# Graph attention on one core: all high halves of a tile before its low halves, a projection moved in the fill, and rounding and masking reordered at the layer change

### What does this kernel compute?

```python
def _gat_layer(x, W, adj):
    proj = x @ W
    Wh, Ws = jnp.split(proj, 2, axis=-1)
    scores = Wh @ Ws.T
    a = jax.nn.softmax(scores, axis=-1) * adj
    out = a @ Wh
    out = out + x
    return jax.nn.leaky_relu(out, 0.01)

def reference(x, adj, W):          # x 2048x256, adj 2048x2048, W 2x256x512
    y = x
    for l in range(2):
        y = _gat_layer(y, W[l], adj)
    return layernorm(x + y)        # over the last axis, without gain or bias
```

### What was edited?

`weigh` runs the 16 highs of all four groups first, then the 16 lows. The semaphore that told that a group of probabilities was used becomes two, one for highs and one for lows, so a high group's buffer comes free when its highs are through, and GpSimd and the last tile's VectorE step wait for the lows. The eighth projection (`project(l, 7)`) stands ahead of the third scores instead of behind them, and the rounding and the rest that belong to projections 5 to 7 and to the second layer's query matrix are placed differently on ScalarE and VectorE. At the layer change VectorE transposes tile 14 ahead of masking tile 15, ScalarE rounds tile 14 ahead of issuing the moves of tile 15, and the last transposition of the next layer's input, with its rounding, comes one projection earlier.

```diff
@@ -130,7 +130,8 @@
         last_transposed = sem("last_transposed")
         last_hi_ready = sem("last_hi_ready")
         last_split = sem("last_split")
-        probsT_used = sem("probsT_used")
+        highs_used = sem("highs_used")
+        lows_used = sem("lows_used")
         pv_lo_ready = sem("pv_lo_ready")
         pv_rest_ready = sem("pv_rest_ready")
         pv_sum_ready = sem("pv_sum_ready")
@@ -272,7 +273,10 @@
                                         ALU.subtract).then_inc(yT_split, 1)
 
             def split_probsT(l, t, j):
-                pool.wait_ge(probsT_hi_ready, C * (l * T + t) + j + 1)
+                g = l * T + t
+                pool.wait_ge(probsT_hi_ready, C * g + j + 1)
+                if not (isinstance(t, int) and g == 0):
+                    pool.wait_ge(lows_used, C * (g - 1) + j + 1)
                 nc.gpsimd.tensor_tensor(probsT_lo[:, j, :], probsT[:, j, :], probsT_hi[:, j, :].bitcast(F32),
                                         ALU.subtract).then_inc(probsT_split, 1)
 
@@ -338,7 +342,11 @@
                 step(l, T - 2, 0)
                 step(l, T - 1, 1, split_next=False)
                 if l < L - 1:
-                    step(l, T, 0, split_next=False)
+                    split_probsT(l, T - 2, 0)
+                    split_probsT(l, T - 2, 1)
+                    add_x(l, T - 3, 1)
+                    split_probsT(l, T - 2, 2)
+                    split_probsT(l, T - 2, 3)
                     step(l, T + 1, 1, split_next=False)
                     add_x(l, T - 1, 1)
                 else:
@@ -396,7 +404,7 @@
 
             def scale_pv_lo(l, t, b):
                 g = l * T + t
-                act.wait_ge(probsT_used, C * (g + 1))
+                act.wait_ge(lows_used, C * (g + 1))
                 act.wait_ge(inv_sum_ready, g + 1)
                 if not (isinstance(t, int) and g < 2):
                     act.wait_ge(pv_sum_ready, g - 1)
@@ -409,7 +417,7 @@
                 if isinstance(t, int) and g == 0:
                     act.wait_ge(m_ready, L)
                 else:
-                    act.wait_ge(probsT_used, C * (g - 1) + j + 1)
+                    act.wait_ge(highs_used, C * (g - 1) + j + 1)
                     act.wait_ge(probsT_split, C * (g - 1) + j + 1)
                 nc.scalar.copy(probsT_hi[:, j, :], probsT[:, j, :]).then_inc(probsT_hi_ready, 1)
 
@@ -422,7 +430,8 @@
 
             def round_last(j):
                 act.wait_ge(last_transposed, j + 1)
-                act.wait_ge(probsT_used, C * (LAST - 1) + j + 1)
+                act.wait_ge(highs_used, C * (LAST - 1) + j + 1)
+                act.wait_ge(probsT_split, C * (LAST - 1) + j + 1)
                 nc.scalar.copy(probsT_hi[:, j, :], scores[:, j, :]).then_inc(last_hi_ready, 1)
 
             def exponentials(l, s, b):
@@ -455,11 +464,14 @@
                     normalise(s - 4, b)
                 if values:
                     for j in range(C):
-                        if j == 2 and isinstance(s, int) and s == 2:
-                            wh_round(l, U - 1)
                         round_probsT(l, s - 2, j)
                 if scoring:
                     exponentials(l, s, b)
+                    if isinstance(s, int) and s == 1:
+                        wh_round(l, 6)
+                        if l == 0:
+                            m_round(1)
+                        wh_round(l, 7)
                     if not natural(l, s):
                         move_last_quadrants(l, s, b)
 
@@ -491,9 +503,6 @@
                 wh_round(l, 4)
                 wh_round(l, 5)
                 step(l, 1, 1, values=False, finishing=False)
-                wh_round(l, 6)
-                if l == 0:
-                    m_round(1)
                 step(l, 2, 0, finishing=False)
                 step(l, 3, 1)
                 with act.Fori(2, T // 2 - 1) as u:
@@ -514,8 +523,10 @@
                     keys_round(l + 1, 0)
                     keys_round(l + 1, 1)
                     exponentials(l, T - 1, 1)
+                    for j in range(C):
+                        round_probsT(l, T - 2, j)
                     move_last_quadrants(l, T - 1, 1)
-                    step(l, T, 0, split_next=False, scoring=False)
+                    scale_pv_lo(l, T - 3, 1)
                     for u in range(2, 6):
                         keys_round(l + 1, u)
                     step(l, T + 1, 1, split_next=False, scoring=False)
@@ -525,8 +536,8 @@
                     keys_round(l + 1, 6)
                     store_y(l + 1, 2)
                     wh_round(l + 1, 0)
+                    keys_round(l + 1, 7)
                     wh_round(l + 1, 1)
-                    keys_round(l + 1, 7)
                     wh_round(l + 1, 2)
                     store_y(l + 1, 3)
 
@@ -612,6 +623,7 @@
 
             def rest_of_last(j):
                 dve.wait_ge(last_hi_ready, j + 1)
+                dve.wait_ge(lows_used, C * (LAST - 1) + j + 1)
                 nc.vector.tensor_tensor(probsT_lo[:, j, :], scores[:, j, :], probsT_hi[:, j, :].bitcast(F32),
                                         ALU.subtract).then_inc(last_split, 1)
 
@@ -656,7 +668,7 @@
             def last_tile():
                 t, b = T - 1, 1
                 g = (L - 1) * T + t
-                dve.wait_ge(probsT_used, C * (g + 1))
+                dve.wait_ge(lows_used, C * (g + 1))
                 nc.vector.scalar_tensor_tensor(out=pv_sum[:, b, :], in0=pv[:, b, 0:D],
                                                scalar=inv_sum[:, b:b + 1], in1=x_all[:, L - 1, t, :],
                                                op0=ALU.mult, op1=ALU.add).then_inc(pv_sum_ready, 1)
@@ -674,6 +686,10 @@
                 if values:
                     transpose_probs(l, s - 2, b)
                     invert_sum(l, s - 2, b)
+                if first and s == 2:
+                    if l == 0:
+                        m_rest(1)
+                    wh_rest(l, 7)
                 if scoring:
                     maximum(l, s, b, 0)
                 if finishing:
@@ -682,12 +698,12 @@
                     maximum(l, s, b, 1)
                 if finishing:
                     leaky_relu(l, s - 3, 1 - b)
+                if first and s == 1:
+                    wh_rest(l, 5)
                 if scoring:
                     for c in range(2, C):
                         maximum(l, s, b, c)
                     negate_max(l, s, b)
-                    if first and s == 2:
-                        wh_rest(l, U - 1)
                 if last and finishing:
                     statistics(s - 3, 1 - b)
                     if not scoring:
@@ -721,11 +737,8 @@
                 wh_rest(l, 3)
                 step(l, 0, 0, values=False, finishing=False)
                 wh_rest(l, 4)
-                wh_rest(l, 5)
                 step(l, 1, 1, values=False, finishing=False)
                 wh_rest(l, 6)
-                if l == 0:
-                    m_rest(1)
                 step(l, 2, 0, finishing=False)
                 step(l, 3, 1)
                 if last:
@@ -765,8 +778,11 @@
                     negate_max(l, T - 1, 1)
                     keys_rest(l + 1, 0)
                     keys_rest(l + 1, 1)
+                    transpose_probs(l, T - 2, 0)
+                    invert_sum(l, T - 2, 0)
                     mask(l, T - 1, 1)
-                    step(l, T, 0, scoring=False)
+                    add_values(l, T - 3, 1)
+                    leaky_relu(l, T - 3, 1)
                     for u in range(2, 6):
                         keys_rest(l + 1, u)
                     step(l, T + 1, 1, scoring=False)
@@ -777,8 +793,8 @@
                     leaky_relu(l, T - 1, 1)
                     store_y(l + 1, 2)
                     wh_rest(l + 1, 0)
+                    keys_rest(l + 1, 7)
                     wh_rest(l + 1, 1)
-                    keys_rest(l + 1, 7)
                     wh_rest(l + 1, 2)
                     store_y(l + 1, 3)
 
@@ -894,8 +910,11 @@
 
             def weigh(l, t, b):
                 g = l * T + t
-                if isinstance(t, int) and t < 2:
-                    pe.wait_ge(wh_split, (l + 1) * U - 1 + t)
+                first = isinstance(t, int) and t == 0
+                if first:
+                    pe.wait_ge(wh_split, (l + 1) * U - 1)
+                elif isinstance(t, int) and t == 1:
+                    pe.wait_ge(wh_split, (l + 1) * U)
                 else:
                     pe.wait_ge(pv_sum_ready, g - 1)
                 whole = not natural(l, t)
@@ -904,25 +923,25 @@
                         pe.wait_ge(probsT_hi_ready, C * g + j + 1)
                     else:
                         pe.wait_ge(last_hi_ready, j + 1)
-                    if isinstance(t, int) and t == 0 and j == C - 1:
+                    if first and j == C - 1:
                         pe.wait_ge(wh_split, (l + 1) * U)
-                    first, final = j == 0, j == C - 1
                     for i in range(JB):
```

(17 more changed lines are left out.)

### What does the profiler show before the change?

The page is one execution under the profiler, slowest core; times in us unless marked ns, Lnnn a source line. Parts: engine busy times, 40 slices in busy tenths (PEclk is TensorE's granted clock), DMA queues, the critical chain, the costliest instruction groups (busy, mean ns, idle before and its releaser), DMA issues.

```text
span 431.1 us, 8132 instructions
## 1 busy us (share of the span) xinstructions
PE 419.5 (97%) x2234; PEld 360.3 (84%) x2234; DVE 330.6 (77%) x626; ACT 213.9 (50%) x507; POOL 236.8 (55%) x273
## 2 busy tenths in 40 slices
PE   8999999999999999999999989999999999999994
PEld 7888888888888888888788878888888888888894
DVE  2635798888888887888555569898888888888965
ACT  4523466545454545445433345564655555555550
POOL 2100157656565656565551005787777777777672
PEclk9999999999999999999999999999999999999998
DMA  8402767676666666665500067675866676767401
GB/s 285 203 0 52 204 192 206 197 197 187 198 187 196 187 198 188 190 193 180 173 2 0 17 194 206 191 223 157 248 197 207 192 209 185 212 178 217 145 12 39
DMA packets 33399, 71.62 MB, mean 166 GB/s; under 512 B 8800, under 2 KB 12896, under 8 KB 29280
## 3 DMA queue, kind: packets, MB, share of 16 engines
q1 hardware_dynamic: 27424, 63.20, 48.9%
q10 hardware_dynamic: 5952, 8.13, 7.2%
HBM read 36.70 MB, written 2.10 MB: 90 GB/s over the span
## 4 chain that ended last, share of the span: by engine, by line
PE 86%; DVE 6%; POOL 3%; ACT 2%; issue 1%; ACTq 0%; POOLq 0%; DVEq 0%
PE pv L913 25%; PE pv L923 13%; PE scores L881 13%; PE scores L882 13%; PE scores L883 13%; PE scores L859 2%; PE scores L861 2%; PE scores L860 2%; DVE bank_max L568 2%; ACT scores L432 2%; POOL probsT_lo L276 2%; DVE probs L590 1%; PE tp L821 1%; PE pv L841 1%; PE pv L840 1%
## 5 line engine op out<-in xcount | busy, mean ns | idle before, releaser
L276 POOL TENSOR_TENSOR probsT_lo<-probsT,probsT_hi 128x512 fp32r<-128x512 f32 x124 | 161.2, 1327 | 5.8 <-ACT probsT_hi L414 5.8
L913 PE MATMUL pv<-wh,probsT_hi 128*128 128x512 f32 x496 | 135.0, 394 | 0.3 <-ACT probsT_hi L414 0.3
L432 ACT ACTIVATE scores<-scores,neg_max 128x512 f32<-128x512 f32 x128 | 84.4, 660 | 95.3 <-DVE neg_max L573 95.3
L271 POOL TENSOR_TENSOR yT_lo<-yT,yT_hi 128x256 fp32r<-128x256 f32 x32 | 23.8, 743 | 143.7 <-ACT yT_hi L395 143.7
L881 PE MATMUL scores<-keys_hi,yT_hi 128*128 128x512 f32 x256 | 100.0, 391 | 2.1 <-DVE probs L590 2.1
L568 DVE TENSOR_REDUCE bank_max<-scores 128x1 f32<-128x512 f32 x128 | 86.7, 687 | 19.7 <-PE scores L883 19.5
L590 DVE TENSOR_TENSOR probs<-scores,adj_sb 128x512 f32<-128x512 f32 x128 | 82.6, 685 | 24.3 <-ACT scores L432 23.6
L883 PE MATMUL scores<-keys_hi,yT_lo 128*128 128x512 f32 x256 | 100.1, 391 | 0.0
L882 PE MATMUL scores<-keys_lo,yT_hi 128*128 128x512 f32 x256 | 100.1, 391 | 0.0
L913 PEld LDWEIGHTS pv<-wh,probsT_hi 128*128 128x128 f32 x496 | 86.6, 189 | 13.4 <-issue 0.5
L923 PEld LDWEIGHTS pv<-wh,probsT_lo 128*128 128x128 f32 x512 | 77.9, 189 | 11.6 <-POOL probsT_lo L276 1.4
(11 more groups left out here) (85 smaller groups left out, 369.8 us busy)
## 6 DMA issues: line engine op xcount, KB each, us to landing
adj_sb<-in_adj_dram SPq DMA_DIRECT2D x32, 1024.0 KB, 5.2
moved<-probs SPq DMA_DIRECT2D x372, 64.0 KB, 2.0
moved<-probs ACTq DMA_DIRECT2D x124, 64.0 KB, 2.7
out_dram<-normed SPq DMA_DIRECT2D x16, 128.0 KB, 4.9
moved<-in_L_gnn_W_stack_dram SPq DMA_DIRECT2D x2, 512.0 KB, 6.1
x_all<-in_x_dram SPq DMA_DIRECT2D x2, 512.0 KB, 5.3
x_all<-in_x_dram SPq DMA_DIRECT2D x1, 768.0 KB, 7.5
x_all<-in_x_dram SPq DMA_DIRECT2D x1, 256.0 KB, 2.9
```

The costliest lines, as they stand in the source:

```text
L271: nc.gpsimd.tensor_tensor(yT_lo[:, b, :, :], yT[:, s, :, :], yT_hi[:, b, :, :].bitcast(F32), ALU.subtract).then_inc(yT_split, 1)
L276: nc.gpsimd.tensor_tensor(probsT_lo[:, j, :], probsT[:, j, :], probsT_hi[:, j, :].bitcast(F32), ALU.subtract).then_inc(probsT_split, 1)
L432: nc.scalar.activation(scores[:, c, :], scores[:, c, :], ACT.Exp, bias=neg_max[:, b:b + 1], accum_out=bank_sum[:, b, c:c + 1]).then_inc(ex ...
L913: nc.tensor.matmul(pv[:, b, :], hi, wh[:, m, :], start=first and i == 0, stop=False)
```

### How fast was the old version?

| what | us |
|---|---|
| median of three runs | 433.69 (433.25 to 434.17) |
| the profiled execution's own time | 432.91 |
| its span in the trace | 431.1 |
| PE (TensorE matmuls) busy | 419.5, 97% of the span |
| DVE (VectorE) busy | 330.6, 77% |
| POOL (GpSimd) busy | 236.8, 55% |
| ACT (ScalarE) busy | 213.9, 50% |

### What did the forecast say?

TensorE was taken to bound the kernel nearly everywhere; 0.4 + 1.4 (fills) + 0.5 (layer change) + 0.9 (pace) + 0.2 (end) = 3.4 us, so 433.7 less 3.4 is 430.3 us, range 428.3 to 432.5.

### Did it help?

The edit saved 1.3% of the run time.

The changed kernel takes 427.84 us (median, 427.50 to 428.51) against 433.47 us for the kernel before beside it: a ratio of 0.9869, 95% interval 0.9853 to 0.9884, or 5.6 us less. The forecast was 430.3 us with a range of 428.3 to 432.5.

The account below looks back on a forecast made before the run.

Parts of the forecast that it names:

- What bounds the kernel: Whole kernel: TensorE bounds it nearly everywhere, busy without a gap between the fills; its idle stretches and matmul pace can shorten the time.
- The fills: TensorE's idle time ahead of the third scores, both layers: the last projection runs there, taking about 0.4 and 1.4 us off.
- The pace: Matmuls of each tile: highs first should save 0.06 us times 31 tiles, 1.9 us, counted half at 0.9.
- The layer change: Between layers: tile 14 goes ahead of masking tile 15 and the wait for GpSimd's lows falls behind 16 highs, about 0.5 us.
- The end: At the kernel's end: the last tile's rounding no longer waits for lows, giving some 0.2 us.
- The strongest way to the other side: Scores after 16 narrow matmuls: 0.2 us slower per tile, about 4.3 us net, giving about 435; slower overall had 0.05.

### Why the gain was foreseen in kind and undersized by two fifths

The measured gain of 5.6 us has three main causes, each shown by a kernel with that part alone or added last. The largest two are of one size. TensorE takes a tile every 11.006 us instead of 11.073 once all wide high matmuls run ahead of the narrow low ones: 0.067 us times 31 tiles, 2.1 us. The eighth projection fills TensorE's idle time ahead of the third scores: put there alone, it took the kernel to 430.76 us, 2.4 less than before (2.1 in the traces). The layer change gives about 1.1 us and the end 0.2. The forecast counted 3.4 us: of the 2.2 that it lacked, 1.2 were in the pace, 0.6 in the layer change and 0.3 in the fills.

- **What bounds the kernel (right).** TensorE bounds it nearly everywhere, and what shortens its chain shortens the time. In the middle of both layers TensorE runs tile after tile at an even pace before and after, and the stretches of twelve tiles there lost 0.8 us each, once a lone stall of 0.21 in one traced execution is left out.

- **The fills (right, one size short).** TensorE stands idle ahead of the third scores until VectorE has masked the tile before. Of this the prediction counted 0.4 us in the first layer, all that the record showed there, and 1.4 in the second, the length of the projection that fills it. With the projection moved alone, the first way shrank by 0.68 us and the second fill by 1.42. The first was short because the busy-time record hides part of a stall: a wide matmul stands 0.39 us in the record while the next may start after 0.23 (a narrow one 0.28 and 0.12), so a hole of 0.59 us between starts shows as 0.43 us idle; the second score behind the hole starts another 0.08 us late. The Trainium skill, in Perfetto Trace Analysis, opening note, calls matmul busy time a bad metric for judging how near a kernel is to its limit, because matmuls are pipelined; this trace agrees, by those 0.16 us.

- **The pace (the step that failed).** The prediction worked out 0.06 us per tile, 1.9 us, from the high groups' 0.91 us behind scores and 0.93 behind lows, and then halved it to 0.9, for fear that the scores would start slower behind 16 lows than behind four. No row stood behind the halving, and the slowing did not come. In the kernel before, 24 scores took 5.49 us from their first start to the next highs, behind four lows:

```profile
289.84 0.40 PE L881 MATMUL scores<-keys_hi,yT_hi 128*128 128x512 f32 x1
...
295.33 1.07 PE L913 MATMUL pv<-wh,probsT_hi 128*128 128x512 f32 x4
```

In the changed kernel, behind 16 lows, they take 5.47:

```profile
274.45 0.40 PE L897 MATMUL scores<-keys_hi,yT_hi 128*128 128x512 f32 x1
...
279.92 3.79 PE L931 MATMUL pv<-wh,probsT_hi 128*128 128x512 f32 x16
```

Behind 16 lows the first five scores stand 0.229 to 0.236 us apart and the others 0.227; behind four lows, with lows and highs alternating ahead of them, eight of the first nine are slow. The 0.02 us that the scores gain is lost again by the lows, which take 1.91 us in one run and took 1.89 in four. With the order of highs and lows changed alone, tiles stood 11.01 us apart at once; with the highs in two runs per tile, 11.03; so the cost is about 0.022 us for each run of wide matmuls that starts behind narrow ones. It is not the waits between the groups: with every wait moved ahead of the tile, groups still started 1.40 us apart, as with the waits in place. The term that was counted at 0.9 us measured 2.1.

- **The layer change (right in kind, half the size).** The prediction took 0.5 us from 0.59 us of idle time; about 1.1 us came. Between starts the idle time was again longer. In the kernel before, the first highs of tile 14 start 0.56 us behind the last transposition, where they start 0.03 us behind it when nothing holds them, and the lows of that tile lose about 0.6 us more. Putting the highs first took some 0.25 us of what the lows lost: alone it saved 0.45 us from tile 12 to 15, 0.20 of it pace. The reorder, on top of the two other parts, took what the highs lost and saved 0.46 us between tiles 12 and 15. About 0.4 us of what the lows lost is still there in the changed kernel, so the wait for GpSimd did not vanish wholly behind the 16 highs. Another 0.40 us, which the prediction did not count, came on the way to the second layer: the last queries had waited about 0.3 us for the lows of the last keys, which are made one projection earlier now. Alone the reorder gave only about 0.6 us (ratio 0.9980 to 1.0000), since with interleaved lows TensorE then waited 0.7 us for GpSimd's third group.

- **The end (size right, cause another).** From tile 12 of the second layer to the end the kernel lost 0.30 us, 0.2 of it behind the start of tile 14; the prediction said 0.2, because the last tile's rounding would no longer wait for lows. The rounding of its fourth group did end 1.3 us earlier, counted from the start of tile 14, but TensorE had not waited for it: the last tile's highs start 5.67 us behind the start of tile 14 before and after. What went is a stall of 0.2 us at the last tile's first lows (at 420.22 us before), which waited for VectorE; now 32 high matmuls run ahead of them. That the size came out was luck.

- **What the prediction did not see: the parts lean on each other.** The highs put first alone gained only 1.1 us, because the fourth high group then comes before VectorE has made the rest of the eighth projection: TensorE lost 1.02 us in the first layer and 0.28 in the second. Moving the projection takes this wait away. The two together gained 4.3 us where they gained 1.1 and 2.4 alone, and these 1.30 us of waits are gone from the trace. The forecast of the full change lost nothing by this, but a trial of the order alone would have shown half of its worth.

- **The strongest way to the other side** was that 16 narrow matmuls slow the following scores by 0.2 us a tile. The 5.47 us against 5.49 refute it.

What stays open is why a wide matmul behind a narrow one starts a few nanoseconds late. Tiles take 11.073, 11.027 and 11.006 us with four, two and one runs of wide matmuls behind narrow ones. That it goes with the width and not with the operands the traces show too: highs behind scores, both wide, start 0.227 us apart at once, and wide scores behind the narrow matmuls of a projection (at 49.36 us of the changed kernel) begin with the same five slow starts, 0.231, 0.236, 0.228, 0.232 and 0.231 us. The mechanism under it is not shown. The Trainium skill, in TensorE: Matmul & The Clock Gate, section Back-to-back issue gap, puts the isolated gap between matmuls of N columns at N/2.4 + 2.5 ns, which is about 216 ns for 512 columns and, as an estimate from the formula, 109 for 256; it adds that in a stream this counts too much at large widths. This trace, at full granted clock, has more and not less: 227 ns for wide ones in a long run, about 233 behind narrow ones, and 119 for narrow ones. The measurement decides.

### What carries over to other kernels?

Where TensorE is bound by its own stream, group matmuls of one width: each change from narrow to wide cost 0.022 us here, and three per tile fell away. Read holes from start to start and not from idle time, for the record of pipelined matmuls hid 0.16 us of each stall. Count a term at what its rows give, and halve it only for a row that speaks against it. When an operand's consumer is moved earlier, look at once for what its last group waits for: here the order paid in full only after the projection feeding it had been moved too.

### What did the runs show of the hardware that was not expected?

- The slow start of wide matmuls behind narrow ones is independent of how many narrow ones stand ahead: behind four, eight or sixteen lows, in the kernel before, the one with two runs per tile and the changed one, a run of highs or scores loses 0.02 to 0.04 us at its start.
- Waiting once for a whole tile instead of group by group cost 86 us (518.85 us): TensorE waited 65.9 us, in 31 waits, for GpSimd's lows, which take 5.2 us per tile and for which the kernel before waits 0.3 us, once.
